# A causal language-model tower: the mask goes into the score banks from ScalarE, the negated maximum through a broadcast stationary operand

## The edit

ScalarE writes the mask into all 512 columns of a bank of `ps_s`, and the transposed mask into a bank of `ps_st`, and TensorE's score matmuls add to what is there (`start=False`). The tile `shift` is gone: the negated maximum, now in bf16, is itself the stationary operand, one column read 128 times with step zero, against the identity. At the start one matmul goes into each of the four banks, and the mask is transposed once.

```diff
@@ -152,8 +152,8 @@
     qs = sb("qs", [P, 2, PAIRS, N5], F16)
     ks = sb("ks", [P, 2, PAIRS, 2, N5], F16)
     vs = sb("vs", [P, 2, GB, H, HV], F16)
-    negm = sb("negm", [P, 4, 4], F32)
-    shift = sb("shift", [P, 2, 4, T], BF16)
+    negm = sb("negm", [P, 4, 4], BF16)
+    mask_st = sb("mask_st", [P, P], BF16)
     pr = sb("pr", [P, 4, 4, T], F32)
     pr_lo = sb("pr_lo", [P, 4, 4, T], F16)
     rec = sb("rec", [P, 8], F32)
@@ -222,7 +222,8 @@
     r_sum, r_hi, r_lo = sem("r_sum"), sem("r_hi"), sem("r_lo")
     st_out = sem("st_out")
     st_q, st_k = sem("st_q"), sem("st_k")
-    shifted = sem("shifted")
+    s_open = sem("s_open")
+    s_seed, st_seed = sem("s_seed"), sem("st_seed")
     s_ready, mx, st_ready, p_exp, p_lo, pv = sem("s_ready"), sem("mx"), sem("st_ready"), sem("p_exp"), sem("p_lo"), sem("pv")
     o_rec, o_free, o_ctx = sem("o_rec"), sem("o_free"), sem("o_ctx")
     c_stat, c_mvs, c_ves, c_rstd, c_xn = sem("c_stat"), sem("c_mvs"), sem("c_ves"), sem("c_rstd"), sem("c_xn")
@@ -589,13 +590,17 @@
         def step(n, par, ga, gc, la, lc, A, B, C, prep):
             b, c = n - 1, n - 2
 
-            def shifts(i, u):
-
-                act.wait_ge(mx, i * UNITS + u + 1)
-                wait(act, st_ready, i * UNITS + u - 1)
-                for h in range(4):
-                    last = nc.scalar.activation(shift[:, u % 2, h, :], mask_ts[:, :], ACT.Identity, bias=negm[:, u % 4, h:h + 1])
-                last.then_inc(shifted, 1)
+            def seed_scores(u):
+
+                i = b + u // UNITS
+                wait(act, mx, i * UNITS + u % UNITS - 1)
+                nc.scalar.activation(ps_s[u % 2][:], mask_ts[:, :].unsqueeze(1).broadcast_to([P, 4, T]), ACT.Copy).then_inc(s_seed, 1)
+
+            def seed_scores_t(u):
+
+                i = b + u // UNITS
+                wait(act, p_exp, i * UNITS + u % UNITS - 1)
+                nc.scalar.activation(ps_st[u % 2][:], mask_st[:, :].unsqueeze(1).broadcast_to([P, 4, T]), ACT.Copy).then_inc(st_seed, 1)
 
             for s in range(SLOTS):
                 for k, kind, j in v_uses(B, s):
@@ -615,15 +620,14 @@
                             act.wait_ge(s_bias_a, la * 2 + 2)
                         nc.scalar.activation(qk_hl[:, w, j, 0, :], ps_a[:, :], ACT.Identity,
                                              bias=bqk[:, 2 * w + j:2 * w + j + 1]).then_inc(a_hi, 1)
-                if s < SLOTS - 1:
-                    if B:
-                        shifts(b, s + 1)
-                elif A:
-                    shifts(n, 0)
+                if B if s + AHEAD + 1 < UNITS else A:
+                    seed_scores(s + AHEAD + 1)
                 if B:
                     act.wait_ge(st_ready, b * UNITS + s + 1)
                     wait(act, pv, b * UNITS + s - 3)
                     nc.scalar.activation(pr[:, s % 4], ps_st[s % 2][:], ACT.Exp, scale=SCORE).then_inc(p_exp, 1)
+                if B if s + 2 < UNITS else A:
+                    seed_scores_t(s + 2)
                 for k, kind, j in a_uses(A, s):
                     if kind in ("qs", "ks"):
                         w = int(kind == "ks")
@@ -652,7 +656,9 @@
                 act.wait_ge(s_ld2, la * 16 + 16)
                 nc.scalar.activation(w2s[:, 0], raw_2, ACT.Copy, scale=WS).then_inc(s_w2h, 1)
 
-        act.wait_ge(s_init, 2)
+        act.wait_ge(s_open, 1)
+        nc.scalar.activation(mask_st[:], ps_a[:, 0:T], ACT.Copy).then_inc(s_open, 1)
+        act.wait_ge(s_open, 6)
         walk(act, step)
 
         act.wait_ge(m_b1, 16)
@@ -699,23 +705,23 @@
                 if u == 0:
                     pe.wait_ge(st_q, i * STACK_Q + STACK_Q)
                     pe.wait_ge(st_k, i * STACK_K + STACK_K)
-                wait(pe, mx, i * UNITS + u - 1)
-                mm(dst[:], ident16[:], mask_ts[:, :].unsqueeze(1).broadcast_to([P, 4, T]), start=True, stop=False)
+                pe.wait_ge(s_seed, i * UNITS + u + 1)
                 for z in range(2):
                     p = 2 * quad + z
-                    last = mm(dst[:, 2 * z:2 * z + 2, :], qs[:, pi, p, tok(bb)], ks[:, pi, p, :, tok(bb)], start=False, stop=z == 1)
+                    last = mm(dst[:, 2 * z:2 * z + 2, :], qs[:, pi, p, tok(bb)], ks[:, pi, p, :, tok(bb)], start=False, stop=z == 1,
+                              skip_group_check=True)
                 last.then_inc(s_ready, 1)
 
             def scores_t(u):
 
                 bb, quad = u // 4, u % 4
                 dst = ps_st[u % 2]
-                pe.wait_ge(shifted, b * UNITS + u + 1)
-                wait(pe, p_exp, b * UNITS + u - 1)
+                pe.wait_ge(mx, b * UNITS + u + 1)
+                pe.wait_ge(st_seed, b * UNITS + u + 1)
                 for h in range(4):
                     p = 2 * quad + h // 2
-                    mm(dst[:, h, :], shift[:, u % 2, h, :], ident16[:], start=True, stop=False)
-                    last = mm(dst[:, h, :], ks[:, pb, p, h % 2, tok(bb)], qs[:, pb, p, tok(bb)], start=False, stop=True)
+                    mm(dst[:, h, :], negm[:, u % 4, h:h + 1].broadcast_to([P, T]), ident16[:], start=False, stop=False, skip_group_check=True)
+                    last = mm(dst[:, h, :], ks[:, pb, p, h % 2, tok(bb)], qs[:, pb, p, tok(bb)], start=False, stop=True, skip_group_check=True)
                 last.then_inc(st_ready, 1)
 
             def times_v(i, pi, u):
@@ -877,6 +883,11 @@
         pe.wait_ge(s_cst, 32)
         pe.wait_ge(s_init, 2)
         pe.wait_ge(s_zero, 2)
+
+        nc.tensor.transpose(ps_a[:, 0:T], cst[:, 1, :], ident).then_inc(s_open, 1)
+        for bank in (*ps_s, *ps_st):
+            mm(bank[:], ident16[:], mask_ts[:, :].unsqueeze(1).broadcast_to([P, 4, T]), start=True, stop=True).then_inc(s_open, 1)
+        pe.wait_ge(s_open, 6)
         walk(pe, step)
 
         def transpose_rows(j, par):
```

## The program it belongs to

```python
# each of four layers (the rotary attention and the experts follow)
h = _layernorm(x, ln1_w[l], ln1_b[l])
q = (h @ wq[l]).reshape(b, t, H, HD)
...
scores = jnp.einsum('bthd,bshd->bhts', q, k) * scale
scores = jnp.where(causal_mask, scores, -jnp.inf)
attn = jax.nn.softmax(scores, axis=-1)
ctx = jnp.einsum('bhts,bshd->bthd', attn, v).reshape(b, t, D)
x = x + (ctx @ w_proj[l] + b_proj[l])
h2 = _layernorm(x, ln2_w[l], ln2_b[l])
ff = jax.nn.relu(h2 @ w1[l] + b1[l]) @ w2[l] + b2[l]
x = x + ff
```

## The kernel as it stood

| | us |
|---|---|
| median of three runs | 2763.73 |
| lowest, highest | 2763.01, 2768.22 |
| span of the profiled execution | 2762.2 |
| TensorE busy | 2363.5 (86%) |
| VectorE busy | 1983.9 (72%) |
| ScalarE busy | 1664.1 (60%) |
| GpSimd busy | 1214.5 (44%) |

### Its profile

The page is one execution under the profiler, slowest core; times in us unless marked ns, Lnnn a source line. Parts: engine busy times, 40 slices in busy tenths (PEclk is TensorE's granted clock), DMA queues, the critical chain, the costliest instruction groups (busy, mean ns, idle before and its releaser), DMA issues.

```text
span 2762.2 us, 68104 instructions
## 1 busy us (share of the span) xinstructions
PE 2363.5 (86%) x22960; PEld 1762.1 (64%) x22960; DVE 1983.9 (72%) x3969; ACT 1664.1 (60%) x4088; POOL 1214.5 (44%) x1469
## 2 busy tenths in 40 slices
PE   3698999988899998899999888999886666579999
PEld 1566667766666776666667666666655444456688
DVE  3777776777777777777777777777776667557763
ACT  1566766657676666666666566666555556576610
POOL 4454444435444544544454444444443445752000
PEclk8899999999999999999999999999998888889999
DMA  6332332233233223323332232233123223433300
GB/s 148 76 68 61 73 55 47 47 64 82 50 76 61 50 47 63 82 48 65 65 58 47 62 56 48 61 67 61 36 48 65 55 54 77 73 120 124 107 9 24
DMA packets 171532, 178.04 MB, mean 64 GB/s; under 512 B 37136, under 2 KB 145552, under 8 KB 171152
## 3 DMA queue, kind: packets, MB, share of 16 engines
q1 hardware_dynamic: 167056, 164.77, 28.1%
q0 software_dynamic: 4096, 8.53, 1.1%
HBM read 125.01 MB, written 48.23 MB: 63 GB/s over the span
## 4 chain that ended last, share of the span: by engine, by line
PE 62%; DVE 16%; issue 11%; ACT 5%; DMA 3%; POOL 2%; DVEq 1%; SPq 1%; ACTq 0%; POOLq 0%
PE ps_c L840 14%; PE ps_c L849 12%; PE ps_a L765 4%; PE ps_c L929 4%; DVE a_x L954 3%; PE ps_a L746 3%; PE ps_st L849 3%; PE ps_s L703 3%; PE ps_s L706 3%; PE ps_st L717 3%; PE ps_st L718 3%; DVE negm L1032 3%; PE ps_c L787 2%; PE ps_a L757 2%; DVE c_x L954 1%
## 5 line engine op out<-in xcount | busy, mean ns | idle before, releaser
L529 POOL TENSOR_TENSOR pr_lo<-pr 128x512 f16<-128x512 f32 x640 | 695.0, 1086 | 1124.5 <-ACT pr L626 1051.7
L597 ACT ACTIVATE shift<-mask_ts,negm 128x128 bf16<-128x128 bf16 x2560 | 811.7, 390 | 199.5 <-DVE negm L1032 199.0
L1032 DVE TENSOR_REDUCE negm<-ps_s 128x4 f32<-128x512 f32 x640 | 436.8, 683 | 267.9 <-PE ps_s L706 267.1
L626 ACT ACTIVATE pr<-ps_st 128x512 f32<-128x512 f32 x640 | 371.4, 580 | 107.7 <-PE ps_st L718 107.6
L717 PE MATMUL ps_st<-ident,shift 128*128 128x128 bf16 x2560 | 375.5, 227 | 45.8 <-ACT shift L597 45.7
L840 PE MATMUL ps_c<-c_xt,w1s 128*128 128x512 f16 x1728 | 401.1, 383 | 9.6 <-DVE act L1122 4.8
L718 PE MATMUL ps_st<-qs,ks 128*128 128x128 f16 x2560 | 375.4, 226 | 4.1 <-issue 4.1
L849 PE MATMUL ps_c<-w2s,hid 128*128 128x256 f16 x3072 | 356.1, 272 | 0.2
L717 PEld LDWEIGHTS ps_st<-ident,shift 128*128 128x128 bf16 x2560 | 259.9, 102 | 91.6 <-ACT shift L597 52.5
L703 PE MATMUL ps_s<-mask_ts,ident 128*128 128x512 bf16 x640 | 257.4, 402 | 64.7 <-DMA ks<-stack_d 49.0
L849 PEld LDWEIGHTS ps_c<-w2s,hid 128*128 128x128 f16 x3072 | 290.7, 98 | 33.8
(11 more groups left out here) (127 smaller groups left out, 3865.1 us busy)
## 6 DMA issues: line engine op xcount, KB each, us to landing
stack_d<-qk_hl SPq DMA_DIRECT2D x80, 512.0 KB, 2.8
qs<-stack_d SPq DMA_DIRECT2D x160, 256.0 KB, 5.0
ks<-stack_d SPq DMA_DIRECT2D x320, 128.0 KB, 5.0
raw_f<-in_L_tok_w_dram SPq DMA_DIRECT2D x8, 1024.0 KB, 6.0
raw_f<-in_L_ffn_W_dram SPq DMA_DIRECT2D x8, 1024.0 KB, 5.3
pr<-in_L_ffn_W_dram SPq DMA_DIRECT2D x7, 1024.0 KB, 6.1
out_dram<-x SPq DMA_DIRECT2D x8, 512.0 KB, 3.1
tokens_d<-c_x SPq DMA_DIRECT2D x4, 512.0 KB, 6.1
```

Of the source, the lines that this page charges most:

```text
L529: nc.gpsimd.tensor_tensor(pr_lo[:, s % 4].rearrange("p h t -> p (h t)"), flat, hi_view(flat), ALU.subtract).then_inc(p_lo, 1)
L597: last = nc.scalar.activation(shift[:, u % 2, h, :], mask_ts[:, :], ACT.Identity, bias=negm[:, u % 4, h:h + 1])
L626: nc.scalar.activation(pr[:, s % 4], ps_st[s % 2][:], ACT.Exp, scale=SCORE).then_inc(p_exp, 1)
L1032: V.tensor_reduce(negm[:, u % 4, :], ps_s[u % 2][:], AX_X, ALU.max, negate=True).then_inc(mx, 1)
```

## Timing with the edit

Slower: a run takes 1.2% more time than it did.

The change makes the kernel slower: 2800.48 us in the median of four runs (2791.55 to 2803.02), against 2763.37 us for the kernel before, a ratio of 1.0124 (95% interval 1.011 to 1.0138).

The account below looks back on a forecast made before the run. TensorE's stream was taken to set the pace in the long middle of the kernel. 65% of 141 us plus about a third of 45.7 us, 92 + 15 = 107 us saved, gave 2,657 us, range 2,612 to 2,715.

Parts of the forecast that it names:

- The 0.22 us of a mask matmul, 141 us in all: TensorE's stream: one 512-column mask matmul fewer in each of 640 units, 0.22 us each, a ceiling of 141 us.
- That the step-zero operand loads like a plain one: TensorE's matmuls with the negated maximum: assumed that a step-zero stationary operand loads like the present one, at no added time.
- The forecast's strongest way to a slower kernel: TensorE's step-zero loads: 0.074 us exposed for each of 2560 adds 190 us, ending near 2,847 us; any slowdown 0.09.
- ScalarE's swap, 1.16 us for 1.27 us a unit: ScalarE's queue: two 512-column PSUM writes, about 1.16 us, replace four 128-column writes, 1.27 us a unit; slightly less work.
- The seeds are issued early enough: ScalarE's mask writes into PSUM: issued at least one slot ahead, so they shouldn't be waited for.
- The shift leaves the way from maximum to scores: Maximum to transposed scores: TensorE's 45.7 us of waits for the shift go, about a third counted as gain, 15 us.
- That VectorE had 0.235 us a slot to spare in the feed-forward: Two feed-forward slots: VectorE busy 6.85 of 7.32 us, leaving 0.235 us a slot against 0.22 saved, hardly room for jitter.
- 65% of the ceiling: Share of TensorE's 141 us expected to come through, 92 us, as VectorE is nearly full and TensorE elsewhere waits for others.

## Review

### Why the prediction was wrong

**Main cause.** It was forecast that the kernel would get 107 us faster, to 2,657 us; it became 37 us slower, 2800.48 for 2763.37. The cause is an order between two engines which the change doesn't name. ScalarE used to write four shift tiles (1.27 us) ahead of each exponential. Now there is one write of 0.59 us. The exponential ends earlier, GpSimd starts its subtraction `pr_lo` earlier, and this now comes just ahead of VectorE's subtraction of two SBUF operands in the feed-forward slots. VectorE then waits for GpSimd: the median of this subtraction went from 682 to 1210 ns, 114 us more over 256 instructions, some 100 of them behind `pr_lo`, in slots where VectorE had almost no time left. With GpSimd made to wait for VectorE in these slots, and the change otherwise whole, no subtraction took over 687 ns and the kernel 2728.88 us, 1.4% less than the kernel before. With one seed moved ahead of the exponential, and nothing added, it took 2733.1 us, 1.3% less. With GpSimd writing zeros into `pr_lo` and reading nothing, 121 of the subtractions still began beside it, and none of these took over 689 ns. With only the transposed bank seeded, and TensorE's mask matmul back for the other, it took 2813.13 us in one run, again with subtractions of 1180 ns in the median.

**The 0.22 us of a mask matmul, 141 us in all.** Right as a price of TensorE's stream: the 640 mask matmuls started 0.216 us (median) before the next one, 138 us. TensorE's busy time fell by 71 us in the slower kernel, and by 94 us (2363.5 to 2269.4) where GpSimd was held back; it fell by less than the price partly because more of it was spent at the lower clock.

**That the step-zero operand loads like a plain one.** Right. The load has a median of 98 ns in both kernels, and a pair of such a matmul and a score matmul follows the next every 0.11 us at full clock in both. The forecast's strongest way to a slower kernel was a slow load of this operand; that wasn't it.

**ScalarE's swap, 1.16 us for 1.27 us a unit.** Near enough: 0.594 + 0.601 = 1.20 us. The seeds are issued early enough: TensorE waited 3.0 us for those of `ps_s` and 3.0 us for those of `ps_st`.

**The shift leaves the way from maximum to scores, which was counted as a gain of 15 us, and nothing was put down for what it had held back.** This is the step that failed. TensorE's wait of 45.7 us for the shift did go. But the shift writes were also what held the exponential back until VectorE was through, and the forecast took every instruction's duration as fixed. The only way to a slower kernel that it priced was the load of the step-zero operand. When the order in the old kernel alone was turned, the exponential ahead of the shifts, it went from 2763.07 to 2827.26 us (part of which is TensorE waiting for the later shift, 99.7 us for 45.7).

**That VectorE had 0.235 us a slot to spare in the feed-forward.** The reading was right and pointed at the place: 6.85 us busy of the 7.32 of two slots. It was used for a small discount, as one reason to take 65% of the ceiling. A better use was to ask what could make VectorE's own instructions longer.

**The size without the collision.** 107 us was too much in any case. The comparisons without it give 40 us (GpSimd made to wait) and 36 us (one seed moved). With GpSimd's reads for `pr_lo` left out of both kernels, one run each, it is 35 us as the times stand (2701.11 and 2666.28 us), or 41 us with each taken against the kernel before on its own chip. In the profiled run of the kernel with GpSimd held back, the quickest of its four, TensorE's busy time fell by 94.1 us and its idle time rose by 49.4 us, from 398.7 to 448.1, which leaves the 44.7 us by which that span is shorter. The waits moved rather than went. The 45.7 us for the shift became 3.9 us for its seed, but TensorE's product with V now waited 62.3 us, for 16.0, until VectorE had read the bank of the product before (`o_hl`), and its projections 36.7 us for 23.6 at their single bank (`qk_hl`). In two slots ahead of the feed-forward in which VectorE was busy 6.25 of 6.64 us the length stayed the same. So of the 15 us that the forecast took from the shift's wait nothing shows as less idle time. The other part is the clock. The granted clock had a mean of 0.950 before and 0.934 in that kernel; time at the low level, counted half, is 138 us of the span before and 179 us there. Of this 107 and 137 us lie where TensorE was busy, so up to 30 us of the saved stream came back as slower matmuls. This is an account of where the time lies. That the added idle time is what lowered the clock was not tested.

### What to carry to other kernels

Work taken from a queue moves everything behind it to an earlier time. Before counting it as a gain, lay the new start times of the engines behind it over what VectorE and GpSimd do then. Where a GpSimd instruction reads SBUF and a VectorE instruction has two inputs there, the one that comes second can pay. When an instruction that the diff doesn't touch gets longer in the trace after, with the same shape and count, look for what now runs beside it. And price a saving slot by slot: two slots with TensorE busy 7.29 of 7.44 us gave back 0.40 of the 0.43 us taken out, two with VectorE busy 6.25 of 6.64 us gave back nothing.

### What the runs showed of the hardware

A VectorE subtraction of 128x512 with both inputs in SBUF took 0.68 us alone and up to 1.55 us when a GpSimd subtraction had started before it; when VectorE was first, it was GpSimd that took longer, 1.25 us for 1.04. The loss was about 0.14 us less than the overlap of the two records in either order (0.85 us of 0.98, and 0.21 of 0.35). Behind a GpSimd instruction that only wrote, the subtraction took at most 689 ns in 121 cases. VectorE's maximum over PSUM kept its mean of 682 to 684 ns with and without the collision. Moving the exponential 0.6 us back in one engine's queue was worth 2.6% of the whole kernel. A stationary operand of one bf16 column read with step zero loads in 98 ns (median) like a full tile, and ScalarE writes a 128x512 mask from bf16 in SBUF to f32 in PSUM in 0.59 to 0.60 us.
